# Four buffers for the mode weights of a spectral layer instead of two

### What does this kernel compute?

```python
def _spectral_conv(h, w1, w2):
    xf = jnp.fft.rfft2(h)
    top = jnp.einsum('bixy,ioxy->boxy', xf[:, :, :M1, :M2], w1)
    bot = jnp.einsum('bixy,ioxy->boxy', xf[:, :, -M1:, :M2], w2)
    of = jnp.zeros(xf.shape, dtype=xf.dtype)
    of = of.at[:, :, :M1, :M2].set(top)
    of = of.at[:, :, -M1:, :M2].set(bot)
    return jnp.fft.irfft2(of, s=(h.shape[-2], h.shape[-1]))
...
h = jnp.einsum('bhwi,ic->bhwc', x, fc0_w) + fc0_b
h = h.transpose(0, 3, 1, 2)
for l in range(LAYERS):
    sc = _spectral_conv(h, w1r[l] + 1j * w1i[l], w2r[l] + 1j * w2i[l])
    pw = jnp.einsum('bihw,oi->bohw', h, pw_w[l]) + pw_b[l][None, :, None, None]
    y = sc + pw
    mean = y.mean(axis=(0, 2, 3), keepdims=True)
    var = y.var(axis=(0, 2, 3), keepdims=True)
    y = (y - mean) * jax.lax.rsqrt(var + EPS)
    y = y * gamma[l][None, :, None, None] + beta[l][None, :, None, None]
    h = jax.nn.gelu(y, approximate=False)
...
```

### What does the change do?

Chunk c uses buffer c % 4. Buffers 0 and 1 are the two halves of `mode_weights` as before; buffers 2 and 3 are the two quarters of the upper half of the arena, which holds the transposed images of odd quads in the transform and the transposed rows in the inverse stage. Chunk 1 waits as before, chunk 2 waits for the width transform of the last quad, chunk 3 for nothing more, and chunks 4 to 7 for the products of chunk c - 4. TensorE's loop over the chunks has a body of four chunks and two rounds, where it had two chunks and four rounds. The forms of the modes and the PSUM banks still alternate between two sets.

```diff
--- before.py
+++ after.py
@@ -70,6 +70,7 @@
 
         XT = [ARENA[:, i * 8192:(i + 1) * 8192] for i in range(2)]
         X1S = [WM[:, 0, :], X1[:, :]]
+        MW = [WM[:, 1, :], WM[:, 0, :], ARENA[:, 8192:12288], ARENA[:, 12288:16384]]
         XC = [ARENA[:, i * 4096:(i + 1) * 4096].rearrange("p (m f b) -> p m f b", f=2, b=B) for i in range(2)]
         YQ = [ARENA[:, i * 2048:(i + 1) * 2048] for i in range(2)]
         T3 = [ARENA[:, 4096 + i * 2048:6144 + i * 2048] for i in range(2)]
@@ -122,7 +123,7 @@
         S2_CREDIT = 4
         s_s2e = sem("h_transform_read")
         S2E_CREDIT = 4
-        s_wl = [[sem(f"mode_w_loaded{i}{u}") for u in range(2)] for i in range(2)]
+        s_wl = [[sem(f"mode_w_loaded{j}{u}") for u in range(2)] for j in range(4)]
         s_xa = sem("form_a_ready")
         s_xlo = sem("form_b_low_ready")
         s_xhi = sem("form_b_high_ready")
@@ -265,12 +266,15 @@
 
             def mode_weights(L, c):
                 for u in range(2):
-
-                    eng.wait_ge(s_mx, L * 16 + 2 * c + u + 1)
-                    if c == 1:
+                    if c >= 4:
+
+                        eng.wait_ge(s_mx, MX_CREDIT + L * 16 + 2 * (c - 4) + u + 1)
+                    elif c == 1 and u == 0:
                         eng.wait_ge(s_s2, S2_CREDIT + (L * NQ + 6) * 2 + 2)
-                    eng.dma_start(WM[:, 1 - c % 2, u * 2048:(u + 1) * 2048],
-                                  t["modew"][L * 8 + c, :, u * 2048:(u + 1) * 2048]).then_inc(s_wl[c % 2][u], 16)
+                    elif c == 2 and u == 0:
+                        eng.wait_ge(s_s1, S1_CREDIT + (L * NQ + 7) * 2 + 2)
+                    eng.dma_start(MW[c % 4][:, u * 2048:(u + 1) * 2048],
+                                  t["modew"][L * 8 + c, :, u * 2048:(u + 1) * 2048]).then_inc(s_wl[c % 4][u], 16)
 
             def layer(L):
                 def weights(n):
@@ -417,10 +421,11 @@
                 widths(L, q, i, 1)
                 heights(L, q - 1, 1 - i, 1, ahead)
 
-            def modes(L, c, i, first):
-
+            def modes(L, c, j, round):
+
+                i = j % 2
                 for u in range(2):
-                    pe.wait_ge(s_wl[i][u], 16 * (L * 4 + first + 1))
+                    pe.wait_ge(s_wl[j][u], 16 * (L * 2 + round + 1))
                     pe.wait_ge(s_xa, L * 16 + c * 2 + u + 1)
                     pe.wait_ge(s_xlo, L * 16 + c * 2 + u + 1)
                     pe.wait_ge(s_xhi, L * 16 + c * 2 + u + 1)
@@ -432,7 +437,7 @@
                                 m = (u * 2 + x) * KY + kyh * 8 + kyp
                                 at = x * 512 + kyp * 64
                                 last = pe.matmul(PS[i * 2 + u][kyh * 64:kyh * 64 + 64, at:at + 64],
-                                                 WM[:, 1 - i, m * 64:m * 64 + 64],
+                                                 MW[j][:, m * 64:m * 64 + 64],
                                                  XC[i][:, m, :, :].rearrange("p f b -> p (f b)"), start=True, stop=True)
                     last.then_inc(s_mx, 1)
 
@@ -507,9 +512,9 @@
                 forward(L, 7, 1)
                 for g in range(2):
                     heights(L, 7, 1, g)
-                with pe.Fori(0, 4) as h:
-                    for i in range(2):
-                        modes(L, h * 2 + i, i, h)
+                with pe.Fori(0, 2) as h:
+                    for j in range(4):
+                        modes(L, h * 4 + j, j, h)
                 pe.wait_ge(s_pwl, 64 * (L + 1))
                 for g in range(4):
                     turn(L, 0, 0, g)
```

### What does the profiler show before the change?

One profiled execution on the slowest core, in us unless ns is written; L12 is line 12 of the kernel. 1 busy time (PEld: TensorE's weight loads), 2 busy tenths in 40 slices (PEclk: granted clock), 3 DMA queues, 4 the chain that ended last, 5 costly groups with the idle time before them and its releaser, 6 DMA issues. The chain is left out here.

```text
span 2721.5 us, 84100 instructions
## 1 busy us (share of the span) xinstructions
PE 2079.8 (76%) x33032; PEld 1332.1 (49%) x33058; DVE 1800.3 (66%) x3215; ACT 1753.5 (64%) x1969; POOL 260.1 (10%) x180
## 2 busy tenths in 40 slices
PE   2555779938779966788984787997888497888886
PEld 0233655515555533574542565553222366777775
DVE  4444458868658868847867865883000378999998
ACT  2333444446568866656885655887998246888886
POOL 0000000000000000000000000000000203544444
PEclk9788899969889987899996889998999598999999
DMA  5444469987459987666997746997453100000001
GB/s 184 151 150 149 180 231 364 358 279 262 155 217 325 362 308 254 237 236 219 355 362 244 256 146 224 359 356 261 142 164 118 33 2 1 0 0 0 0 0 23
DMA packets 198269, 521.71 MB, mean 192 GB/s; under 512 B 43548, under 2 KB 46684, under 8 KB 189916
## 3 DMA queue, kind: packets, MB, share of 16 engines
q1 hardware_dynamic: 187868, 485.63, 51.3%
q10 hardware_dynamic: 9216, 33.56, 3.2%
q0 software_dynamic: 1024, 0.27, 0.1%
HBM read 347.13 MB, written 172.23 MB: 191 GB/s over the span
## 5 line engine op out<-in xcount | busy, mean ns | idle before, releaser
L587 ACT ACTIVATE y_in<-y_in,bn_scale_shift 128x1024 f32<-128x1024 f32 x448 | 548.7, 1235 | 154.8 <-DMA y_in<-y_scratch 142.9
L756 DVE STREAM_TRANSPOSE arena<-y_in 128x1024 f32<-128x1024 f32 x256 | 305.8, 1223 | 203.4 <-ACT y_in L579 139.6
L389 PE MATMUL ps<-arena,c_w_forward 32*32 32x512 f32 x4096 | 210.7, 843 | 255.7 <-DVE mode_weights L763 132.9
L629 ACT ACTIVATE row_modes<-ps,layer_params 128x1024 f32<-128x1024 f32 x256 | 284.6, 1112 | 184.9 <-PE ps L481 148.4
L481 PEld LDWEIGHTS ps<-c_w_inverse,arena 64*128 64x128 f32 x4096 | 251.3, 189 | 209.1 <-issue 209.1
L475 PE MATMUL ps<-y_in,pointwise_w 64*64 64x512 f32 x2048 | 276.2, 608 | 41.0 <-DVE arena L799 19.5
L799 DVE STREAM_TRANSPOSE arena<-ps 128x512 f32<-128x512 f32 x256 | 250.5, 1051 | 81.2 <-PE ps L460 80.2
L481 PE MATMUL ps<-c_w_inverse,arena 64*128 64x128 f32 x4096 | 300.7, 287 | 0.0
L805 DVE BATCH_NORM_STATS2 bn_stats<-row_modes 128x512 f32 (+1 forms) x256 | 171.4, 670 | 118.8 <-ACT row_modes L629 117.1
L1121 POOL TENSOR_TENSOR tokens_normed<-tokens_normed,ffn_bias 128x768 f32<-128x768 f32 x120 | 219.0, 1825 | 232.7 <-DVE tokens_normed L1647 232.7
L1304 PE MATMUL pm<-w_ffn_centered,message_t 128*64 128x130 f32 x2880 | 188.7, 281 | 58.1 <-ACT message_t L1418 56.9
(11 more groups left out here) (186 smaller groups left out, 3336.5 us busy)
## 6 DMA issues: line engine op xcount, KB each, us to landing
y_in<-y_scratch SPq DMA_DIRECT2D x512, 512.0 KB, 5.3
mode_weights<-in_modew SPq DMA_DIRECT2D x64, 1024.0 KB, 7.3
y_scratch<-row_modes SPq DMA_DIRECT2D x256, 256.0 KB, 4.5
y_scratch<-row_modes SPq DMA_DIRECT2D x512, 128.0 KB, 4.6
y_scratch<-y_in ACTq DMA_DIRECT2D x64, 512.0 KB, 3.7
mode_weights<-x_parts SPq DMA_DIRECT2D x96, 72.0 KB
x_parts<-modes SPq DMA_DIRECT2D x12, 192.0 KB, 2.6
modes<-in_x SPq DMA_DIRECT2D x4, 384.0 KB, 4.8
```

The costliest lines, as they stand in the source:

```text
L389: last = pe.matmul(ps1[cb][32 * j:32 * j + 32, :], C1[row, wh, :], xts[i][row, j * 32:j * 32 + 32, wh, n * 16:n * 16 + 16], start=(wh == 0 ...
L587: act.activation(YC[:, k % 4, :], YC[:, k % 4, :], ACT.Gelu, bias=SS[:, 1:2], scale=SS[:, 0:1]).then_inc(s_hc, 1)
L629: act.activation(YO[k % 4], psY[k % 2][:, :], ACT.Identity, bias=PRM[:, 2:3]).then_inc(s_ye, 1)
L756: dve.transpose(XT[i][:, k * CH:k * CH + CH], YC[:, k % 4, :]).then_inc(s_xt, 1)
```

### How fast was the old version?

| | |
|---|---|
| time, median of 3 runs | 2723.85 us (2721.59 to 2727.73) |
| the profiled execution's own time, its span | 2723.19 us, 2721.5 us |
| busy: TensorE, VectorE, ScalarE | 76%, 66%, 64% |
| mode products (L434), 4096 matmuls | 139.2 us busy, 41.4 us idle ahead of them |
| mode weight transfers, 64 of 1 MB | 7.3 us median from issue to landing |
| mean HBM traffic | 191 GB/s over the span |

### What happened to the run time?

Run time stayed within half a per cent, down by 0.30%.

The changed kernel takes 2715.11 us (median of 12 runs, 2710.78 to 2720.31), against 2723.53 us for the kernel before in the same comparison: a ratio of 0.9970, with a 95% interval of 0.9961 to 0.9979. That is 8.4 us, where 15 us were forecast. The profiled execution has a span of 2710.7 us; it took 2712.32 us.

The account below looks back on a forecast made before the run. Weight DMA was taken to pace the late mode products, then ScalarE at 2.13 us a half chunk; 2.9 us plus about 1 us, 3.9 us a layer, made 15 us over four layers: 2709 us, range 2700 to 2722.

Parts of the forecast that it names:

- weight transfers paced the late part of each mode stage: Late in each mode stage: a half chunk takes 2.52 us, the transfers 2.5 us for each MB, so the DMA sets the pace.
- requesting chunks 1 to 3 together would take them off the path: Ahead of the stage: 6 MB requested at 738.25 are in by about 755, and transfers then lead by two chunks.
- the saving would count in full: After the mode products: staging waits for the last PSUM read, so all 3.9 us a layer count, 15 us over four layers.
- the sum: Mode products: 2.9 us from eight half chunks plus about 1 us from an earlier gap, 3.9 us a layer, 15 us in all.
- the stall of 2.01 us under "issue": Mode products of the kernel before: TensorE stands still for 2.01 us while transfers are busy, possibly for instruction fetches.
- the strongest way to no gain: Mode products: fetches behind a 6 MB burst, loop body doubled, cost 4 to 5 us a layer, about 2727 us; slower 0.12.
- a saving of 1 us a layer in the first part of the stage: Early in each mode stage: one earlier gap of about 1 us goes as well.
- the pace without weight waits: Mode products: ScalarE's second-form copy and PSUM read per half chunk remain, at a pace of 2.13 us.
- the saving in the late half: Mode products: eight half chunks at 2.13 instead of about 2.50 us save 2.9 us a layer.
- the bound on the gain: Four mode stages: TensorE's waits for weights, 17.4 us in 36 gaps, were taken to bound the gain.

### Why the prediction had the direction right and the gain too large

**What was right.** The prediction said that weight transfers paced the late part of each mode stage, that requesting chunks 1 to 3 together would take them off the path, and that the saving would count in full. The changed kernel shows no wait for mode weights, where the kernel before had 17.4 us of them, and the time fell by 8.4 us (0.9970, interval 0.9961 to 0.9979). The time lay inside the stated range of 2700 to 2722 us, 6 us above the 2709 us given as likeliest. That it did is in part luck: a gain and a loss that the sum had both wrong offset each other.

**The main cause of the outcome.** The gain of the last eight half chunks of each stage was 19.0 us over four layers (79.6 to 60.6 us), and the first eight gave 11.0 us of it back (85.9 to 96.9 us). They gave it back because TensorE stood still for its own instructions: the first pass through a loop body has to be fetched, and the change put more weight traffic beside it while it doubled the body. The products' idle time under "issue" rose from 5.4 to 21.5 us, and each of the 12 stalls of over 0.5 us ended 1.25 to 1.56 us after a 16 KB packet of TensorE's instruction queue was in. Three runs bear this out. With the transfers of chunks 1 to 7 left out, the same code took 66.1 us for the first eight and its products had no such idle time; the time fell by 30 us to 2685.03 us. With the stage written out in one pass, so that the second round's code had to be fetched as well, the last eight rose from 60.6 to 79.1 us and the kernel took 2731.72 us. With the refills requested later, as late as in the kernel before, the first eight fell to 84.5 us, and the waits for weights came back: 2723.15 us. So against that run the early refills bought 17.5 us in the second half of the stages for 12.4 us in the first.

The Trainium skill, in "Runtime: NRT & Kernel Launch", section "Instruction fetch mechanics", says that an engine's sequencer fetches its code over a DMA queue of its own in 16 KiB blocks, with room for 128 KiB on TensorE. The traces agree on the block, 2.28 MB in 139 packets. They agree with the room too, as far as a four-chunk body of 1024 instructions can show it: its second round ran with no stall and added no packets, while the same products written out brought 4 packets more a layer. The same section says that crossing a block costs one bump of the DMA queue's tail, mostly hidden, and prefers full unrolling where possible. Here the measurement decides otherwise: beside the transfers a block cost up to 3.6 us, and unrolling cost 16 us.

**The step that failed: the stall was a rival and not a term.** The prediction saw the stall of 2.01 us under "issue" in the kernel before, named instruction fetches behind weight packets as its possible cause, put the price at 4 to 5 us a layer, and left it out of its sum as the strongest way to no gain. It came, and at about that price: the products' idle time under "issue" grew by 16.1 us, 4.0 us a layer, and the products of the first eight half chunks, the idle time left out, took 2.9 us longer in all. The change also removed 8.0 us of waits for weights, forms and PSUM reads from the first eight, so that the net loss there was 11.0 us. Evidence was there to include it: the loop body visibly doubled in the diff, and a first pass beside traffic already had its stall. The sum even counted on a saving of 1 us a layer in the first part of the stage, which became a loss of 2.75 us.

**A term that was mis-sized.** The prediction put the pace without weight waits at 2.13 us for each half chunk, ScalarE's copy and PSUM read, and so the saving in the late half at 2.9 us a layer. Measured were 15.16 us for eight, 1.90 us each, and 4.75 us a layer. That is also under the 2.09 us that the prediction took for the products of a half chunk: 64 products alone take 2.09 us up to the end of the last one, but in an unbroken run the next 64 start after 1.90 us. So a break cost 0.19 us more than the wait of 0.43 us that the profile shows, and the 17.4 us of waits were not the bound on the gain that the prediction called them. ScalarE did keep its pace of 2.13 us in the second round (774.62 to 776.75), but it was not waited for: it lays out second forms four half chunks ahead of the products. So the last eight half chunks wait for only four more forms, and beside the last four products ScalarE has only PSUM reads to do. These are records of that round in the changed kernel's timeline:

```profile
774.62 1.06 ACT L614 ACTIVATE arena<-modes 64x1024 f32 x1
...
776.75 1.06 ACT L614 ACTIVATE arena<-modes 64x1024 f32 x1
...
782.10 2.86 ACT L619 ACTIVATE modes<-ps 128x1024 f32 x3
```

The two errors partly cancelled: 19.0 us gained in the late halves, where 12 us were forecast, and 11.0 us lost in the early ones, where 4 us of saving were.

**What stays open.** Body length and traffic were not separated cleanly for two against four chunks. With the longer body alone, in the kernel before, the time did not move (ratio 1.0000, interval 0.9987 to 1.0013), as the new stalls largely took the place of waits for weights (idle time of the products under "issue" 5.4 to 11.3 us, for weights 17.4 to 13.1 us); with the four-chunk body and late refills the first eight were as short as before. What the four buffers would give over a body of two chunks was not tried: the kernel has the weight addresses fixed in its code, so its four buffers need four chunks in the body. Why a fetch starts late beside the transfers, by the order in a queue or by something else, no run separates.

### What carries over to other kernels?

When buffers are added by unrolling a loop over them, the first pass through the longer body is fetched while the new, earlier transfers fill the DMA queues; count the loop's code in the sum, and look for stalls under "issue" that are in the first round and not in the later ones. Such a stall in the profile before is a term of the forecast as soon as the change adds code or traffic beside it. For a resource pace taken from the middle of a stage, ask whether the last items need all of that resource's work.

### What was not expected of the hardware?

Code that is fetched beside weight transfers stalled TensorE by up to 3.61 us a block. Without them the products of the same code had no such wait, although a packet took as long (0.95 to 1.41 us). After the stall of 3.33 us the granted clock fell too: in the stretch from 765 to 770 us of the changed kernel it was 0.66, on average between the two levels of 1.2 and 2.4 GHz, where the stretches around it had 1.00, so a stall costs more than its own length (162 matmuls took 6.15 us there, and 5.00 us with the refills left out).

```profile
760.00:765.00 5.00, 2.60 (x90) 2.51 (x87) 2.77 (x4) 4.16 (x4) 0.00 (x0) 1.00 0.99 360
765.00:770.00 5.00, 4.06 (x99) 4.06 (x98) 1.39 (x2) 1.82 (x2) 0.00 (x0) 0.66 0.80 297
770.00:775.00 5.00, 4.75 (x162) 4.64 (x160) 3.19 (x5) 4.81 (x6) 0.00 (x0) 1.00 1.02 362
```
